# Bunching GpSimd's gathers at VectorE's subtractions in a three-layer cross network

## What was changed

GATHER_AT is replaced by GATHERS_OVER. When GpSimd's list comes to an item that VectorE subtracts (layer 2, groups 0, 3, 6), GpSimd waits until VectorE has multiplied the item after it, which is the point at which VectorE turns to that subtraction, and then issues 3, 3 or 2 gathers in a row. Tile 3 is gathered ahead of the rounds as well; round 0 issues no gathers, and rounds 1 to 12 gather tiles 4 to 15. The gathers themselves are the same 128.

```diff
-GATHER_AT = (2, 4, 6, 8, 10, 12, 14, 16)
+GATHERS_OVER = {(2, 0): (0, 1, 2), (2, 3): (3, 4, 5), (2, 6): (6, 7)}
...
-            for t in range(3):
+            for t in range(4):
                 for i in range(GATHERS):
                     gather(t, i)
             for r, place in PLACES:
-                if place in GATHER_AT and 0 <= r < TILES - 3:
-                    gather(r + 3, GATHER_AT.index(place))
                 item = item_at(r, place)
+                if item and subtracted_by_dve(*item) and item[0] == 2 and r < TILES - 3:
+                    pool.wait_ge(s_z, POS[item] + 2)
+                    for i in GATHERS_OVER[item[0], item[2]]:
+                        gather(r + 3, i)
                 if item and is_split(item[0], item[2]) and not subtracted_by_dve(*item):
                     subtract(*item)
```

## What the kernel has to compute

```python
e = stack([tbl_0[ids[:, 0]], ..., tbl_31[ids[:, 31]]], axis=1)   # (512, 32, 16)
x0 = h = e
for i in range(3):
    z = (x0[:, :, None, :] * h[:, None, :, :]).reshape(B, 32 * G, 16)   # G = 32, 64, 64
    y = relu(einsum('oc,bce->boe', W[i], z) + b[i][None, :, None])      # 128 outputs
    if i != 2:
        x_keep, h = y[:, :64], y[:, 64:]
    else:
        x_keep = y
    xs.append(x_keep)
z = sum(concatenate(xs, axis=1), axis=2)
h = concatenate([z, dense_ctx], axis=1)
h = maximum(h @ W_top1 + b_top1, 0); h = maximum(h @ W_top2 + b_top2, 0); y = h @ W_top3
```

## Baseline

| | |
|---|---|
| time, median of 3 runs | 580.72 us (580.0 to 580.85) |
| profiled execution | 579.87 us, span 578.1 us, granted TensorE clock 0.973 |
| busy: VectorE / TensorE / GpSimd / ScalarE | 508.8 / 497.1 / 427.5 / 264.3 us |
| share of the chain that ended last: VectorE / TensorE | 59% / 14% |
| GpSimd subtractions (L303) | 107, 261.8 us, mean 2450 ns |
| GpSimd gathers (L296) | 128, 165.1 us, mean 1290 ns |
| VectorE subtractions (L418) | 53, 136.6 us, mean 2577 ns |
| VectorE waits for xs from DMA | 26.5 us in 2 waits, the last before 49.5 us |

### Its profile

How to read it: one execution, slowest core, us unless ns; L and a number is a source line. 1 busy time by engine, 2 the same in 40 slices (tenths; PEclk the granted TensorE clock), 3 DMA queues, 4 the chain that set the end, 5 groups by cost and what they waited for, 6 DMA issues and landing times.

```text
span 578.1 us, 5133 instructions
## 1 busy us (share of the span) xinstructions
PE 497.1 (86%) x1664; PEld 301.9 (52%) x1664; DVE 508.8 (88%) x410; ACT 264.3 (46%) x319; POOL 427.5 (74%) x240
## 2 busy tenths in 40 slices
PE   0044698989989899999999899999899999999896
PEld 0012345555555556665555456666456567566454
DVE  0225679999999999999999999999999999998890
ACT  2011444544636454546446364646264465644421
POOL 5773039897988989897979889898979674757430
PEclk9995989999999999999999899999999999999979
DMA  8699734484756664566647475667458484250000
GB/s 274 171 330 336 187 101 151 179 247 170 223 181 161 246 171 165 200 194 228 199 170 220 184 207 202 148 197 231 153 175 252 171 233 168 78 213 1 0 2 0
DMA packets 33965, 102.86 MB, mean 178 GB/s; under 512 B 6257, under 2 KB 18801, under 8 KB 23570
## 3 DMA queue, kind: packets, MB, share of 16 engines
q1 hardware_dynamic: 29842, 101.47, 54.5%
q0 software_dynamic: 4096, 1.06, 1.6%
HBM read 97.26 MB, written 5.24 MB: 177 GB/s over the span
## 4 chain that ended last, share of the span: by engine, by line
DVE 59%; issue 15%; PE 14%; DMA 4%; POOL 3%; ACT 2%; DVEq 1%; SPq 1%; ACTq 0%
DVE z L404 46%; DVE zl L418 7%; PE y L487 7%; POOL xg L296 3%; PE y L499 2%; PE y L480 2%; PE y L481 2%; DVE zrest L413 2%; DVE sum L426 1%; DVE xy L408 1%; DVE sum L434 1%; ACT zh L326 1%; DMA xs<-xx 1%; DMA xx<-xg 1%; DMA xg<-in_table,idx 1%
## 5 line engine op out<-in xcount | busy, mean ns | idle before, releaser
L303 POOL TENSOR_TENSOR zl<-z,zh 128x1024 fp32r<-128x1024 f32 x107 | 261.8, 2450 | 105.8 <-ACT zh L326 104.9
L487 PE MATMUL y<-z,w_whole 128*128 128x512 f32 x512 | 251.7, 621 | 66.6 <-DVE z L404 66.3
L326 ACT ACTIVATE zh<-z 128x1024 fp32r<-128x1024 f32 x160 | 169.0, 1059 | 186.5 <-DVE z L404 182.2
L296 POOL DMA_INDIRECT xg<-in_table,idx x128 | 165.1, 1290 | 26.4 <-issue 23.0
L487 PEld LDWEIGHTS y<-z,w_whole 128*128 128x128 f32 x512 | 98.1, 197 | 157.7 <-issue 118.7
L418 DVE TENSOR_TENSOR zl<-z,zh 128x1024 fp32r<-128x1024 f32 x53 | 136.6, 2577 | 10.2 <-ACT zh L326 10.2
L480 PE MATMUL y<-zh,w_hi 128*128 128x512 f32 x320 | 134.4, 420 | 6.0 <-ACT zh L326 5.3
L499 PE MATMUL y<-zl,w_hi 128*128 128x512 f32 x320 | 131.6, 501 | 3.0 <-POOL zl L303 3.0
L481 PE MATMUL y<-zh,w_lo 128*128 128x512 f32 x320 | 126.2, 394 | 0.0
L499 PEld LDWEIGHTS y<-zl,w_hi 128*128 128x128 f32 x320 | 60.7, 192 | 52.6 <-issue 38.5
L480 PEld LDWEIGHTS y<-zh,w_hi 128*128 128x128 f32 x320 | 60.5, 189 | 34.8 <-ACT zh L326 13.6
(11 more groups left out here) (32 smaller groups left out, 152.2 us busy)
## 6 DMA issues: line engine op xcount, KB each, us to landing
xb<-xx SPq DMA_DIRECT2D x64, 1024.0 KB, 5.3
xs<-xx SPq DMA_DIRECT2D x64, 256.0 KB, 6.1
xy<-xx SPq DMA_DIRECT2D x16, 512.0 KB, 4.1
xx<-xg SPq DMA_DIRECT2D x32, 128.0 KB, 2.0
xg<-in_table,idx POOLq DMA_INDIRECT x128, 4.7
z<-in_w_split SPq DMA_DIRECT2D x1, 1280.0 KB, 6.7
wt<-in_wt SPq DMA_DIRECT2D x2, 512.0 KB, 8.8
xx<-xg SPq DMA_DIRECT2D x32, 32.0 KB, 1.8
```

What stands on the lines that cost most here:

```text
L296: pool.indirect_dma_start(xg[:, t % X_SLOTS, i * E:(i + 1) * E], None, t_["table"], bass.IndirectOffsetOnAxis(ap=idx[:, t * GATHERS + i:t ...
L303: pool.tensor_tensor(zl_of(layer, t, g), z_of(layer, t, g), zh_of(layer, t, g).bitcast(F32), ALU.subtract).then_inc(s_zl_pool, 1)
L326: act.activation(zh_of(layer, t, g), z_of(layer, t, g), ACT.Copy).then_inc(s_zh, 1)
L487: step = pe.matmul(acc, w_whole[:, n, j, :], zs[:, j, :], start=g == 0 and j == 0, stop=ends and j == GC - 1)
```

## Expected

The prediction took VectorE to set the pace, with TensorE close behind, and took 0.75 us in each of 12 rounds, 9 us off 580.7. It forecast 572 us, between 560 and 586, with 0.62 for faster.

## Timing with the edit

The edit cost 2.0% of the run time.

The changed kernel takes 592.58 us (median of 4 runs, 591.17 to 594.72) against 580.79 us (580.0 to 581.94): a ratio of 1.0205, with a 95% interval of 1.0169 to 1.024. It is slower by 11.8 us. The profiled execution, the slowest of the four, took 594.72 us, span 592.9 us.

A forecast was written before the change was run, and what follows sets the result against it.

The forecast's parts named there:

- VectorE sets the pace and its waits for GpSimd's subtractions are what stretches the round: Round from 265.0 us: VectorE busy 31.54 of 31.60 us; its three subtractions take median 2.51 us, at best 1.22.
- The bunches put GpSimd in a gather when VectorE subtracts: GpSimd's eight gathers fall where VectorE's three subtractions do; all left alone would save about 5 us a round.
- the first collision: GpSimd's subtraction of 273.56 us, at most half a microsecond sooner, still lies across VectorE's at 274.23, which lasts 2.81.
- A gain of 0.75 us a round: Taken in each of 12 rounds, 9 us off 580.7; the late round's bound was 0.9 us less than 31.6.
- The 1.3 us hoped for from the third subtraction: VectorE's third subtraction of a round, left alone by GpSimd, would save about 1.3 us, by the median.
- the 2.5 us of the second: VectorE's second subtraction, at 284.94 us, left alone by GpSimd, would go from 3.68 to 1.22 us.
- a late round of the kernel before without gathers (30.7 us): Bound from the trace: the round from 464.90 to 495.61 us, its subtraction still 2.40 us, 0.9 less than 31.6.
- The way to the other side: Three gathers in a row delay GpSimd's subtractions some 2 us; 0.5 us more a round, 587 us; chance of slower 0.28.
- TensorE stops a gain after some 1.2 us a round: Limit on the round's gain: 31.61 us less TensorE's mean busy time of 30.42 over four rounds, an estimate.

## Review

### Why the prediction was wrong

**The main cause.** The changed kernel is 11.8 us slower, 8.6 us of it in its rounds, because VectorE, which sets the pace of the rounds, spends more time waiting inside its own instructions for GpSimd's subtractions to end. With the gathers in bunches, GpSimd's subtractions stand back to back, in runs of two and three (4.72 and 7.09 us) where a gather stood between them before. A VectorE subtraction that arrives in such a run waits for its end: in the rounds with gathers one arrived 24 times in a GpSimd subtraction with another behind it, and each time it waited for both. In a plain round VectorE's third subtraction went from 2.39 to 3.52 us, the first gave back 0.4 us, the second stayed at 3.6 to 3.7, which makes 0.67 us more, and the round went from 31.79 to 32.46 us, also 0.67 more. VectorE was busy for all but 0.06 us of it. When every VectorE instruction of the rounds took at most one operand from SBUF, so that it no longer waited for GpSimd, the two kernels took 547.88 and 546.63 us: the whole difference was gone, though the bunches and the tile gathered ahead were still there. Gathering the fourth tile ahead alone left the time at 580.14 against 580.49 us.

The Trainium skill, page "SBUF — State Buffer", section "Who interferes with whom", says that a VectorE instruction with two SBUF inputs contends with a GpSimd instruction that reads SBUF, and that one with at most one SBUF input, outside the two-port modes, doesn't. The traces agree: 2.4 to 3.7 us with two SBUF operands beside GpSimd's subtraction, 1.22 us with one of them in PSUM.

Point by point:

- *VectorE sets the pace and its waits for GpSimd's subtractions are what stretches the round.* Right. VectorE is busy 32.41 of 32.47 us in a plain round of the changed kernel, and with only its 53 subtractions freed of that wait (their second operand taken from PSUM) the kernel before fell from 580.49 to 549.11 us.
- *The bunches put GpSimd in a gather when VectorE subtracts.* This is the step that failed, and it failed for the second and the third subtraction. The bunches are placed by VectorE's order, but GpSimd gets to its gathers 1.5, 2.7 and 2.6 us after VectorE has begun its subtraction: it has to finish the subtractions that stand ahead of the bunch in its list. When VectorE comes to its second subtraction at 323.69 us, GpSimd is at the end of the second of three subtractions, and at 332.96 us at the end of the first of two. The gathers begin only at 326.38 and 335.55. VectorE isn't let in between two GpSimd subtractions there, so it sits out a whole one, 2.4 us. The added wait on VectorE's count is long fulfilled by then: the gather follows GpSimd's subtraction after 0.16 us. The prediction followed GpSimd's list only up to the first collision, which it rightly left standing, and took a gain for the other two.
- *A gain of 0.75 us a round.* It was a loss of 0.67 us in each of ten rounds. The 1.3 us hoped for from the third subtraction came with the other sign, 1.13 us lost, and the 2.5 us of the second came to 0.06. (Left alone, the third could have given 1.17 us, 2.39 less 1.22; the 1.3 was taken from a median over all. And the round's 31.6 us was the width of the stretch looked at; the rounds take 31.79.) The prediction took as its measure a late round of the kernel before without gathers (30.7 us). Such a round shows what GpSimd's schedule costs when the gathers are absent, and the change doesn't remove them.
- *The way to the other side, later GpSimd subtractions and a third VectorE subtraction that meets one whole, 0.5 us a round.* The prediction gave this the smaller chance, and it is what happened, at 0.67 us a round. Its other half, that TensorE waits for GpSimd, is seen (7.8 us of such waits in the whole execution against 3.0), but adds nothing to a plain round, where VectorE's longer subtractions make up the whole 0.67 us.
- *TensorE stops a gain after some 1.2 us a round.* Wrong in size: freed of VectorE's waits a plain round took 27.75 us, 4 us under the 31.8 of the kernel before. The estimate took TensorE's busy time for the time it needs. In the kernel before it was busy for 29.9 us of a plain round, with the same matmuls that took 27.75 us once nothing held them up.

The same bunches in a better place show that the position is what counts. With each bunch one GpSimd subtraction earlier, VectorE's first two subtractions took 1.22 us and a plain round 30.14 us, below either kernel. The third still met a run of two and took 3.49 us. The whole gained less clearly: one run of that kernel took 577.02 us, the other three 585.77 to 588.74 with a lower granted clock.

About 3 of the 11.8 us lie outside the rounds and stay partly open. The ten rounds in the middle and the two before them account for 8.6 us. (The two profiled executions, whose spans these parts add up to, are 14.8 us apart: 2.2 ahead of these rounds, 8.6 in them and 4.0 at the end.) The round that begins with tile 2's layer 0 began 2.2 us later in the profiled execution than in the one before, but this point lay between 72.8 and 75.2 us in the profiles of all kernels, with the fourth tile ahead or without. In the profile of the changed kernel the dense layers behind the last round ran at a granted clock of 0.63 and took 4.0 us more than in the profile before, where it was 1.00 (12.9 against 8.9 us from the first dense product to the end of the last). The kernel before with its subtractions freed, which doesn't have the change, showed the same slow end (12.7 us from the first dense product to the end of the last, against 8.9 in its changed counterpart). So the change isn't needed for it; whether it makes it more frequent was not tried.

### What to carry to other kernels

A gap planned on one engine by another engine's order only falls where it should if the first engine is on time: read where it really is on the timeline, and count the work that stands ahead of the gap in its own list. Where two engines lock each other out, short foreign work between the long instructions can let the waiting engine in, and bunching it makes longer blocks. Removing the conflict (here, one operand from PSUM) was worth 31 us, far more than any placing of the gathers moved; it isn't open to this kernel as it stands, since in those trials the operand was another one.

### What the runs showed of the hardware

- A waiting VectorE instruction doesn't always get in between two GpSimd instructions that follow each other. In the changed kernel GpSimd and VectorE, early in the rounds and late (ScalarE too):

```profile
91.88 7.10 POOL L303 TENSOR_TENSOR zl<-z,zh 128x1024 fp32r<-128x1024 f32 x3
95.92 4.16 DVE L420 TENSOR_TENSOR zl<-z,zh 128x1024 fp32r<-128x1024 f32 x1
...
482.64 8.10 POOL L303 TENSOR_TENSOR zl<-z,zh 128x1024 fp32r<-128x1024 f32 x3 [2.33 <-ACT zh L328]
485.98 2.53 DVE L420 TENSOR_TENSOR zl<-z,zh 128x1024 fp32r<-128x1024 f32 x1
...
486.09 1.06 ACT L328 ACTIVATE zh<-z 128x1024 fp32r<-128x1024 f32 x1 [0.66 <-DVE z L406]
```

  At 95.92 us VectorE arrived in the second subtraction of a run (a third of 7.10 us each puts its end at 96.6) and waited for the end of the third (98.98 us, and 1.1 us of its own). At 485.98 us it also arrived in the second, and got in ahead of the third: the run lasts 8.10 us, some 1 us longer. There the third one's input from ScalarE was only ready at 487.15 us, after VectorE had arrived. The changed kernel has 30 such meetings, a VectorE subtraction arriving in a GpSimd subtraction that another one follows. In the 24 of the rounds with gathers the follower's input had been ready for 1.2 to 1.7 us, and VectorE waited for both; in the 6 behind them the input came 0.9 to 1.2 us after VectorE, and VectorE got in. In most of the 24 VectorE was ahead of the follower by less than 0.2 us, but at 95.92 us by 0.65, and layer 0's pair in the changed kernel with its subtractions freed by 0.9 (160.84 us), and these waited as well. In these traces, then, the access goes on to GpSimd's next subtraction if that one is ready when VectorE arrives; no run varied this by itself. The Trainium skill, page "SBUF — State Buffer", section "SBUF: two separate sides", says that whichever starts first has the shared pair of ports for its whole instruction; here the hold went on into the next instruction.
- VectorE can lose even to a subtraction that begins after it. In eleven rounds of the kernel before it began its second subtraction 0.2 us ahead of GpSimd's, at the end of a gather, and took 3.67 to 3.70 us (284.94 against 285.13 us, for one). When the gather had longer to run, VectorE went first: at 95.55 us, 0.73 us ahead of GpSimd's subtraction, it took 1.23 us and GpSimd's took 2.75.
- The lockout of gathers goes one way in these traces. A gather that begins during a VectorE subtraction mostly takes 1.8 us instead of 0.94 and ends 0.81 to 0.84 us after it, while a VectorE subtraction that begins during a gather takes its shortest time, except where a GpSimd subtraction follows within 0.2 us as above. With the bunches one GpSimd subtraction earlier:

```profile
247.63 0.94 POOL L296 DMA_INDIRECT xg<-in_table,idx  x1 [0.30 <-issue]
247.79 1.23 DVE L419 TENSOR_TENSOR zl<-z,zh 128x1024 fp32r<-128x1024 f32 x1 [0.85 <-ACT zh L327]
```

- With the bunches one GpSimd subtraction earlier, TensorE's granted clock fell to half for some 10 us from 226.8 and again from 356.5 us, each time 1.4 us after it had begun the small dense products, with the clock at 1.00 on either side. The two rounds lasted 39.3 and 39.2 us instead of 30.1. The same round took 33.69 us at full clock in the kernel before with no VectorE instruction left to wait for GpSimd, so that some 5.6 us of each go with the clock, an estimate. The third set of dense products in the same execution, from 482.9 us, ran at 1.00.
